# First loads of the summing stage issued during the softmax, its zeroing split between VectorE and GpSimd

## The diff under test

The buffer of the rows (`msg2`) and its four semaphores are made before the softmax, and the sync engine issues the loads of groups 0 to 3 in the softmax's block; in the summing stage it begins with group 4. The zeroing of `acc` is cut in two halves by tiles, the first on VectorE and the second on GpSimd. ScalarE still waits for both. TensorE's wait for `blank` gets a semaphore of its own.

```diff
 softmax_numerators(...)
+        @block.sync
+        def _(sp):
+            for q in range(RING):
+                load_rows(nc, sp, q, q, mtab, tile_row, msg, rows_in)
...
+def load_rows(nc, sp, q, s, mtab, tile_row, msg, rows_in, made=None):
+
+    tiles = load_tiles(nc, mybir.EngineType.SP, tile_row, q)
+    if made:
+        sp.wait_ge(*made)
+    for k in range(QUAD):
+        sp.dma_start(msg[:, s, 2 * k:2 * k + 2, :], mtab[:, bass.ds(tiles[k], 2), :]).then_inc(rows_in[s], 16)
...
 sum_messages(...)
-        msg = sb("msg2", [P, R, TILES, HX])
-        rows_in = [sem(f"rows_in{s}") for s in range(R)]
...
-            def load_rows(q, s, i):
-                tiles = load_tiles(nc, mybir.EngineType.SP, tile_row, q)
+            def load(q, s, i):
                 if again(q, R):
-                    sp.wait_ge(sums_made, QUAD * (q - R + 1))
-                for k in range(QUAD):
-                    sp.dma_start(msg[:, s, 2 * k:2 * k + 2, :], mtab[:, bass.ds(tiles[k], 2), :]).then_inc(rows_in[s], 16)
+                    load_rows(nc, sp, q, s, mtab, tile_row, msg, rows_in, (sums_made, QUAD * (q - R + 1)))
...
+        half = acc.shape[1] // 2
+
         @block.gpsimd
         def _(pool):
+            nc.gpsimd.memset(acc[:, half:, 0:HX], 0.0).then_inc(zeroed, 1)
             pool.wait_ge(setup_in, 32)
...
-            V.memset(blank[:], 0.0).then_inc(zeroed, 1)
-            V.memset(acc[:, :, 0:HX], 0.0).then_inc(zeroed, 1)
+            V.memset(blank[:], 0.0).then_inc(blank_ready, 1)
+            V.memset(acc[:, 0:half, 0:HX], 0.0).then_inc(zeroed, 1)
...
-            pe.wait_ge(zeroed, 1)
+            pe.wait_ge(blank_ready, 1)
```

More of the change, by code:

```diff
@@ L1215, in _, with softmax_numerators @@
                                (0, close, turns[-1] + 3), (1, score), (0, find_cuts)], R, straight=NQ)
-def softmax_numerators(nc, c, cut, cuts_within, alpha, a, most, ss):
+def softmax_numerators(nc, c, cut, cuts_within, alpha, a, most, ss, mtab, tile_row, msg, rows_in):
     with ExitStack() as ctx:
@@ L1343, with sum_messages @@
 NN = NT - 1
-def sum_messages(nc, c, mtab, tile_row, dl, bank_plan, alpha, acc, x, bias, w_norm2, r2, ytab):
+def load_rows(nc, sp, q, s, mtab, tile_row, msg, rows_in, made=None):
[4 more added lines that the diff above has]
+        sp.dma_start(msg[:, s, 2 * k:2 * k + 2, :], mtab[:, bass.ds(tiles[k], 2), :]).then_inc(rows_in[s], 16)
+def sum_messages(nc, c, mtab, tile_row, msg, rows_in, dl, bank_plan, alpha, acc, x, bias, w_norm2, r2, ytab):
     with ExitStack() as ctx:
@@ L1361, in sum_messages @@
         plan_in = sem("plan_in")
-        placed, cleared = sem("sums_placed"), sem("sums_cleared")
+        placed, cleared, blank_ready = sem("sums_placed"), sem("sums_cleared"), sem("blank_ready")
         blank = sb("blank", [P, HX + P], BF16)
@@ L1399, in store @@
                 sp.dma_start(ytab[bass.ds(t * P, P), :], y[:, s, :]).then_inc(y_out[s], 16)
-            pipeline(sp, NQ, [(0, load_rows), (0, mix_tile(load_hx), NM), (4, mix_tile(store), NM)], R)
+            pipeline(sp, NQ, [(0, load), (0, mix_tile(load_hx), NM), (4, mix_tile(store), NM)], R)
             for s in range(2):
                 sp.wait_ge(y_out[s], 16 * len(range(s, NN, 2)))
+        half = acc.shape[1] // 2
         @block.gpsimd
         def _(pool):
+            nc.gpsimd.memset(acc[:, half:, 0:HX], 0.0).then_inc(zeroed, 1)
             pool.wait_ge(setup_in, 32)
@@ L2091, in build @@
                                     mix, ksum, io["b_out"], qtab, xntab, ytab, ss, keytab, key_rows, cuttab, cut_rows, cut, cuts_within)
-            softmax_numerators(nc, c, cut, cuts_within, alpha[:, 0:2 * NS * HEADS], big[:, 0:RL], big[:, RL:2 * RL], ss)
-            sum_messages(nc, c, mtab, tile_row, dl, bank_plan, alpha, acc, io["x"], io["gnn_bias"], io["w_norm2"], ss, ytab)
+            msg, rows_in = sb("msg2", [P, RING, TILES, HX]), gather_semaphores(c, RING)
+            softmax_numerators(nc, c, cut, cuts_within, alpha[:, 0:2 * NS * HEADS], big[:, 0:RL], big[:, RL:2 * RL], ss,
+                               mtab, tile_row, msg, rows_in)
+            sum_messages(nc, c, mtab, tile_row, msg, rows_in, dl, bank_plan, alpha, acc, io["x"], io["gnn_bias"], io["w_norm2"], ss, ytab)
         with (nc.sbuf_tensor("w2", [P, EXPERTS, HIC, D], F32) as w2, nc.semaphore("w1_in") as w1_in,
```

## The computation

```python
ex = jnp.exp(alpha - amax[dst])                       # softmax numerators, by edge and head
denom = jax.ops.segment_sum(ex, dst, num_segments=n)
attn = ex / jnp.maximum(denom[dst], 1e-10)
out = jax.ops.segment_sum(h_src * attn[..., None], dst, num_segments=n)   # h_src: 256 wide, 8 heads
```

## Baseline

| | us |
|---|---|
| median of 3 runs | 2861.79 (2861.36 to 2861.87) |
| the profiled execution, its own time | 2860.37 |
| its span in the profile | 2858.6 |
| PE busy | 2310.0 (81%) |
| DVE busy | 1891.0 (66%) |
| ACT busy | 1140.1 (40%) |
| POOL busy | 1157.5 (40%) |
| L1478 matmuls of the summing stage, x1760 | 421.4 |
| L1433 rows times weights (DVE), x220 | 278.2, mean 1304 ns |
| L1411 addition of the bias (POOL), x49 | 84.1, mean 1717 ns |

### Profiler output for the unedited kernel

How to read it: one execution, slowest core, us unless ns; L and a number is a source line. 1 busy time by engine, 2 the same in 40 slices (tenths; PEclk the granted TensorE clock), 3 DMA queues, 4 the chain that set the end, 5 groups by cost and what they waited for, 6 DMA issues and landing times. The chain is left out here.

```text
span 2858.6 us, 49848 instructions
## 1 busy us (share of the span) xinstructions
PE 2310.0 (81%) x10496; PEld 1676.6 (59%) x10497; DVE 1891.0 (66%) x4172; ACT 1140.1 (40%) x2610; POOL 1157.5 (40%) x1086
## 2 busy tenths in 40 slices
PE   2888667887787888626999999440999999999997
PEld 1555445655555655415777777440677777777775
DVE  6445578997887988798999998672333333333333
ACT  5445356775667766623443434110111111111111
POOL 3067577777777777302111210285111111111111
PEclk9989889999998999958999999555999999999999
DMA  6779678998988988406999998593122222222221
GB/s 165 252 233 313 232 248 289 298 302 280 292 285 274 299 285 294 136 0 213 297 295 292 296 293 254 191 316 136 28 34 34 34 34 34 34 34 34 34 34 23
DMA packets 301579, 532.18 MB, mean 186 GB/s; under 512 B 48063, under 2 KB 183036, under 8 KB 288684
## 3 DMA queue, kind: packets, MB, share of 16 engines
q1 hardware_dynamic: 227596, 287.51, 32.6%
q0 software_dynamic: 58736, 135.68, 18.4%
q10 hardware_dynamic: 15152, 108.04, 10.0%
HBM read 346.81 MB, written 184.23 MB: 186 GB/s over the span
## 5 line engine op out<-in xcount | busy, mean ns | idle before, releaser
L544 POOL DMA_INDIRECT msg<-htab,big x784 | 751.9, 959 | 339.6 <-issue 236.1
L1030 PE MATMUL banks<-big,onehotT 128*128 x1760 | 507.2, 413 | 49.1 <-DVE eprod L1160 45.3
L1913 POOL DMA_INDIRECT out<-big,node x105 | 163.2, 1554 | 707.0 <-DVE big L2018 699.8
L1478 PE MATMUL banks<-msg,onehot 128*128 128x264 f32 x1760 | 421.4, 393 | 21.4 <-DVE msg L1433 13.5
L1030 PEld LDWEIGHTS banks<-big,onehotT 128*128 128x128 f32 x1760 | 317.8, 201 | 120.4 <-issue 80.4
L1966 PE MATMUL banks<-w,big 128*128 x1680 | 381.5, 380 | 2.4 <-DVE big L2009 2.4
L1160 DVE TENSOR_TENSOR eprod<-banks,enc 128x528 f32<-128x528 f32 x440 | 305.9, 705 | 114.8 <-PE banks L1030 69.1
L1478 PEld LDWEIGHTS banks<-msg,onehot 128*128 128x128 f32 x1760 | 326.6, 190 | 91.4 <-issue 37.4
L1944 PE MATMUL banks<-big 128*128 x840 | 379.2, 594 | 0.4 <-issue 0.2
L1966 PEld LDWEIGHTS banks<-w,big 128*128 128x128 f32 x1680 | 320.3, 191 | 90.8 <-issue 52.4
L1079 ACT ACTIVATE enc<-banks 128x512 f32<-128x512 f32 x440 | 258.7, 592 | 126.5 <-DVE eprod L1160 108.1
(11 more groups left out here) (325 smaller groups left out, 2883.7 us busy)
## 6 DMA issues: line engine op xcount, KB each, us to landing
msg<-mtab SPq DMA_DIRECT2D x440, 264.0 KB, 3.5
mtab<-msg ACTq DMA_DIRECT2D x98, 1056.0 KB, 5.6
dl_all<-dlrows SPq DMA_DIRECT2D x110, 256.0 KB, 4.9
big<-xs SPq DMA_DIRECT2D x105, 132.5 KB, 2.1
msg<-htab,big POOLq DMA_INDIRECT x784, 4.2
big<-in_w1t SPq DMA_DIRECT2D x8, 1024.0 KB, 10.9
w<-in_w2t SPq DMA_DIRECT2D x8, 1024.0 KB, 12.7
att_cols<-attr_parts SPq DMA_DIRECT2D x330, 24.0 KB
```

The source lines that it names most:

```text
L544: nc.gpsimd.indirect_dma_start(msg[:, slot, k, :], None, htab, bass.IndirectOffsetOnAxis(ap=src[:, t:t + 1], axis=0)).then_inc(gathered, 16)
L1030: last = nc.tensor.matmul(hdst_ps[b][:, e, :], onehotT[:, s % 2, 2 * k + e, :], hrows[:, bass.ds(blk[k], 1), :].rearrange("p o n -> p (o n)"),
L1478: last = nc.tensor.matmul(bank(mine[k]), onehot[:, s, 2 * k + e, :], msg[:, s, 2 * k + e, :], start=False, stop=(e == 1), skip_group_check ...
```

## Timing with the edit

New time over old: 0.9983, so close to no change.

| | before | after |
|---|---|---|
| median of 22 runs each, us | 2864.02 (2860.5 to 2870.63) | 2860.07 (2853.13 to 2866.04) |
| ratio, 95% interval | | 0.9983 (0.9976 to 0.9989) |
| span of the profiled execution, us | 2858.6 | 2857.7 |
| softmax: first DVE instruction to the next stage's, us | 88.98 | 88.90 |
| summing stage: first DVE instruction to the next stage's, us | 495.56 | 489.70 |

What follows compares the result with a forecast made beforehand. The prediction took VectorE's zeroing to bound the summing stage's first matmul. With it halved and GpSimd held back somewhat, the likeliest gain was 5.0 us: 2861.8 - 5.0 = 2856.8 us, range 2854.3 to 2859.8.

Steps and rivals of the forecast that it cites:

- The zeroing, not the loads, sets the start of the stage: Start of the summing stage: VectorE's 11.06 us zeroing holds back the first one-hot, the weights' copy and so the first matmul.
- The loads are free in the softmax and save little: Softmax: four groups of loads move into 86 us with DMA share 0.00; they save little, since the zeroing hid them.
- Half the zeroing costs VectorE 5.53 us, so 5.53 us are gained there: Start of the summing stage: VectorE's halved zeroing takes 5.53 us instead of 11.06 and ends at 1308.5 instead of 1314.07.
- GpSimd zeroes its half in about 5.6 us: Start of the summing stage: GpSimd's 6,600 elements at 0.84 ns each take 5.6 us, done by 1306 or 1308.6.
- The engines hold each other back and cost 0.5 to 2.7 us of the gain: Zeroing on both engines: if VectorE holds GpSimd back, the gain is 5.0 us; if GpSimd holds VectorE back, 2.8.
- The groups behind only shift with the first one: Rest of the summing stage: later groups only shift, as the ring of four slots starts refilling when the first is summed.
- The stretch of GpSimd's half to 18.5 us: Zeroing on GpSimd, stretched 3.3 times: first matmul 5 us later, time 2866.8 us; chance of slower by over 0.2%: 0.05.

## Review

### Why the prediction was right on the whole, and wrong in three of its terms

The main cause of the outcome is VectorE's shorter zeroing. The first matmul of rows in the summing stage stood behind one memset of 13,200 elements on VectorE; with half of it moved to GpSimd, that matmul came 10.09 us after the start of the stage instead of 16.97, and the stage became 5.86 us shorter (489.70 against 495.56). The kernel took 0.9983 times as long (0.9976 to 0.9989), about 4.9 us less.

- *The zeroing, not the loads, sets the start of the stage.* Right, and shown both ways. With the split alone the first matmul came at 10.28 us and the kernel took 0.9976 times as long as before (0.9964 to 0.9988). With the early loads alone it came at 16.97 us, as before the change, and the ratio was 1.0006 (0.9991 to 1.002).
- *The loads are free in the softmax and save little.* Right: the softmax took 88.90 us with them and 88.98 without. What they save beside the split is 0.19 us on the first matmul.
- *Half the zeroing costs VectorE 5.53 us, so 5.53 us are gained there.* This term was mis-sized: the change gained 6.88 us there. The prediction halved the 11.06 us of the memset's row and left the 2.70 us of idle time ahead of it as a fixed wait. They are one cost, and halving it gains 6.88. With 5,280, 6,600 and 13,200 elements the idle time was 1.05, 1.32 and 2.70 us and the row 4.46, 5.56 and 11.06 us: 1.04 ns per element together, each time. Two memsets in a row on VectorE had 1.32 and 1.33 us ahead of them, and the first matmul did not move (16.97 us). The Trainium skill has the same price in "VectorE: DVE Perf Modes", in the section "Zero memsets can be issued as uint32 (trn2)": a memset takes one cycle per element. By the clock of 0.96 GHz that the Trainium skill gives for VectorE (in "Trainium Kernel Development and Optimization", section "NeuronCore Architecture") that is an estimated 1.04 ns, and the traces agree: (1.32 + 5.56) / 6,600 = 1.042 ns. The row alone gives 0.84 ns.
- *GpSimd zeroes its half in about 5.6 us.* Right: 5.61 us.
- *The engines hold each other back and cost 0.5 to 2.7 us of the gain.* Wrong: it cost nothing that shows. The rows of GpSimd's memset (5.61 us) and VectorE's (5.56 us) overlapped for 3.96 us. VectorE's 5.56 us, with 1.32 us of idle time ahead, is also what it took with GpSimd zeroing nothing. GpSimd's was not run alone, but it met the 5.6 us estimated from its short memsets. The sign of it that the prediction read, an addition on GpSimd stretched to 5.65 us, is real but concerns an operation that reads the on-chip memory. The section "Who interferes with whom" of the Trainium skill's page "SBUF — State Buffer" draws this line: a VectorE instruction with two inputs there contends with a GpSimd instruction that reads it, not with one that only writes. By the same section of the Trainium skill a VectorE instruction with at most one input there, outside the modes that use two ports, does not contend with GpSimd at all. The two memsets agree with that. The GpSimd addition held up by a VectorE memset, which has no input, does not, and there the measurement decides.
- *The groups behind only shift with the first one.* Nearly, but the forecast put at nothing what measured 1.02 us: of the 6.88 us at the first matmul, 5.86 were left at the end of the stage. 0.80 of it is the first group, whose matmuls took 6.41 us instead of 5.61. They ran longer at the lower of TensorE's two clocks: 5.00 us after the first of them the granted clock was still 0.50 (1.2 GHz), while before the change it was up to 1.00 (2.4 GHz) 4.00 us after. The multiplication that feeds the group also took longer, 3.40 instead of 2.87 us, but that is not the cause: with 20 tiles zeroed on VectorE and 30 on GpSimd it took 3.41 us, the clock was at 1.00 after 3.00 us, and the group's matmuls took 5.21. Why the clock rose sooner in one execution than in another stays open. It goes with neither part of the change, as the group took 6.48 us with the split alone, 6.42 with the early loads alone, and 5.59 with the early loads and two memsets on VectorE. With the split alone the gain was 6.69 us at the first matmul and 6.86 at the end of the stage.

The first two wrong terms made the forecast gain too small, both of them: 1.35 us for the memset and 0.5 for the disturbance. Without them the forecast of 5.0 us becomes 6.88 at the first matmul. The third worked the other way, and the 1.02 us lost behind the first matmul bring the gain back to 5.86 in the trace. The forecast of 5.0 us was thus met partly by luck, by errors that cancel in part; the measured 4.9 (3.2 to 6.9) cannot tell 5.0 from 5.9. In absolute terms the median of 2860.07 us lies 3.3 us above the 2856.8 predicted. Of that, 2.2 us are the kernel before, which came out at 2864.02 over 22 runs against 2861.79 over the first three; the rest is that the medians differ by 3.95 us and not by 5.0. The stretch of GpSimd's half to 18.5 us, which the prediction named as the way to a slower kernel, did not happen.

What was left at the head of the stage was small. With no zeroing at all, the first matmul came at 8.80 us, held by the load of a row of norm weights that VectorE needs. With 20 tiles on VectorE and 30 on GpSimd it came at 8.89 us.

### What to carry to other kernels

When a row of the profile is halved, look at the idle time ahead of it that has no named cause: if it grows with the operation's size in other rows of the same kind, it is likely part of the operation and is halved with it. Here the row of another memset in the kernel before (2,048 elements, 1.76 us with 0.38 us of idle time ahead) gave the same 1.04 ns per element. Before work is moved ahead, ask which wait ends last where it is used: 4.2 MB of loads moved into idle DMA time gained nothing, because 14 us of zeroing covered them. Then ask what comes next behind the wait that is removed; here it was a small load 1.3 us away.

### What the runs showed of the hardware

A VectorE memset of 32-bit elements costs 1.04 ns per element, of which the profile shows 0.84 to 0.85 as busy and the rest as idle time with the cause "issue", at 5,280, 6,600 and 13,200 elements (0.86 ns at 2,048). GpSimd's memset showed 5.61 us for 6,600 elements and 6.71 for 7,920, which is 0.85 ns per element, with VectorE's beside it.

A VectorE memset held up a GpSimd addition that reads the on-chip memory, and no trace shows one holding up a GpSimd memset. With the early loads alone the first addition of the bias started at 1312.88 us, inside the memset. This is the view of that one line (duration in ns: least, median, longest):

```profile
L1420 POOL TENSOR_TENSOR x<-x,rows_in x49: 804/1247/9111, 1312.9 to 1735.2; 128x256 f32<-128x256 f32 x49
```

The longest, 9.11 us, is that one; it ended 1.65 us after the memset did (at 1320.34). The addition of the kernel before also ended 1.65 us after its memset (1315.72 against 1314.07). After the change the first addition began at 1311.16 us, took 2.33 us, and again ended 1.65 us after the memset (1311.84). GpSimd rows of the profile are rough, and single additions of 4 to 5 us stand in the traces without a memset beside them, but the same distance three times is more than that. How the hold works stays open. VectorE's one-hot, which has two inputs in the on-chip memory, runs in the first 1.2 us after the memset and may have a share in the 1.65 us. And with two memsets in a row on VectorE, an addition that began 0.45 us before the end of the first one's row took only 0.73 us; the next one took 8.30 us and ended 1.65 us after the second memset. It cost nothing here, as no one waited for the addition.
